# GNN and expert layer: the layer norm folded into a centred W_gnn and a scaled adjacency, with W_gnn's remainder on GpSimd

## What was changed

The mean and the scale of the first layer norm move off x. x is transposed as loaded. TensorE sums W_gnn's columns (ones times W_gnn, in fp32) after the first group of edges, VectorE takes the mean of each column off W_gnn in place, ScalarE rounds it to `wgh`, and GpSimd forms `wgl`. The row scale `rstd` is applied where the transposed adjacency leaves PSUM. The row statistics and roots move to the last blocks and into the adjacency stage. The first product runs its eight matmuls that need only `wgh` ahead of block 3, and its last third behind that block's first group; half of the last product moves behind the first adjacency transposes. W1's load is issued with the other loads.

```diff
 # SyncE: W1 is loaded into stage[1] with the other loads; W3 still waits for wg_lo
 # GpSimd, ahead of the other work that follows its constants
+            def gnn_weight_rest(k):
+                g.wait_ge(S["wg_hi"], k + 1)
+                g.tensor_tensor(wgl[:, k, :], stage[0][:, k * D:(k + 1) * D], wgh[:, k, :].bitcast(F32),
+                                ALU.subtract).then_inc(S["wg_lo"], 1)
+            for k in range(K):
+                gnn_weight_rest(k)
 # ScalarE
-                act.wait_ge(S["d_wg"], 16)
                 for k in ks:
+                    act.wait_ge(S["wg_mid"], k + 1)
                     act.copy(wgh[:, k, :], stage[0][:, k * D:(k + 1) * D]).then_inc(S["wg_hi"], 1)
-                act.activation(xn1[:, t % 2, :], x_sb[:, t, :], ACT.Identity, scale=rstd[:, t:t + 1],
-                               bias=bias_n[:, t:t + 1]).then_inc(S["xn_done"], 1)
-                    round_hi(u, aTh[:, u[1], :], tbank(u)[:, :])
+                    if u in (("a", 0, 0), ("a", 2, 0), ("a", 4, 0)):
+                        act.wait_ge(S["rstd_done"], 1 + u[1] // 2)
+                    act.wait_ge(S["tr_ready"], T.index(u) + 1)
+                    act.activation(aTh[:, u[1], :], tbank(u)[:, :], ACT.Copy, scale=rstd[:, u[1]:u[1] + 1])\
+                       .then_inc(S["tr_hi"], 1)
 # TensorE
-                pe.wait_ge(S["xn_done"], t + 1)
-                v = xn1[:, t % 2, :].rearrange("r (k p) -> r k p", k=K)
+                pe.wait_ge(d_x[t], 16)
+                v = x_sb[:, t, :].rearrange("r (k p) -> r k p", k=K)
+            def column_sums():
+                pe.wait_ge(S["tr_done"], 1)
+                pe.wait_ge(S["d_wg"], 16)
+                for k in range(K):
+                    ins = pe.matmul(bank[7][:, :], ones[:, :], stage[0][:, k * D:(k + 1) * D], start=k == 0, stop=k == K - 1)
+                ins.then_inc(S["wg_sum"], 1)
 # x_product
-                    k = m // 3
-                    a, w = ((nTh, wgh), (nTl, wgh), (nTh, wgl))[m % 3]
+                    k, term = (m // 3, m % 3) if t else (m // 2, m % 2) if m < 2 * K else (m - 2 * K, 2)
+                    if t == 0 and term == 0:
+                        pe.wait_ge(S["wg_hi"], k + 1)
+                    if t == 0 and term == 2:
+                        pe.wait_ge(S["wg_lo"], k + 1)
+                    a, w = ((nTh, wgh), (nTl, wgh), (nTh, wgl))[term]
...
-            BETWEEN = {1: [(0, None), (1, None)], 3: [(0, i) for i in range(6)] + [(2, None)]}
-            for t in range(1, NT - 1):
-                BETWEEN[2 * t + 2] = [(t, 0), (t, 1), (t, 2)] + ([(t + 2, None)] if t + 2 < NT else [])
-                BETWEEN[2 * t + 3] = [(t, 3), (t, 4), (t, 5)]
+            BETWEEN = {2: [(2, None)]}
+            for t in range(1, NT):
+                BETWEEN[2 * t + 1] = ([(0, 4), (0, 5)] if t == 1 else []) + [(t, 0), (t, 1), (t, 2)] + ([(t + 2, None)] if t + 2 < NT else [])
+                BETWEEN[2 * t + 2] = [(t, 3), (t, 4), (t, 5)]
+            BETWEEN[NB - 1] = [(NT - 1, 0)]
+            x_transposes(0)
+            x_transposes(1)
             for g, (t0, size, _) in enumerate(GROUPS):
+                if g == 1:
+                    column_sums()
+                if t0 == 3 * BT:
+                    for sixth in range(4):
+                        x_product(0, sixth)
...
-            for sixth in range(6):
-                x_product(NT - 1, sixth)
+            x_product(NT - 1, 1)
+            x_product(NT - 1, 2)
...
             a_transposes(("a", 0, 0))
             a_transposes(("a", 1, 0))
+            for sixth in range(3, 6):
+                x_product(NT - 1, sixth)
 # VectorE
+            def gnn_weight_centred(k):
+                w = stage[0][:, k * D:(k + 1) * D]
+                v.scalar_tensor_tensor(w, bank[7][:, :], -1.0 / D, w, ALU.mult, ALU.add).then_inc(S["wg_mid"], 1)
             parts(1, 1)
-            x_stats((0, 1)).then_inc(S["std_req"], 1)
             onehots(2)
             parts(2, 0)
+            v.wait_ge(S["offs_done"], 1)
+            windows(0)
+            windows(1)
             move(2)
             parts(2, 1)
+            windows(2)
 # VectorE, in the loop over blocks
                 if q == 0:
-                    v.wait_ge(S["offs_done"], 1)
-                    windows(0)
-                    roots(0)
-                    x_stats((2, 3)).then_inc(S["std_req"], 1)
-                    windows(1)
-                    windows(2)
-                if q == 1:
-                    for k in range(K):
-                        gnn_weight_rest(k)
-                    roots(1)
-                if q == 2:
-                    x_stats((4, 5))
-                if q == 3:
-                    x_stats((6, 7)).then_inc(S["std_req"], 1)
-                if q == 4:
-                    roots(2)
+                    v.wait_ge(S["wg_sum"], 1)
+                    for k in range(K):
+                        gnn_weight_centred(k)
+                if q == 12:
+                    x_stats((0, 1)).then_inc(S["std_req"], 1)
+                if q == 15:
+                    roots(0)
...
-                    tr_rest(u, aTl[:, u[1], :], tbank(u)[:, :], aTh[:, u[1], :])
+                    v.scalar_tensor_tensor(aTl[:, u[1], :], tbank(u)[:, :], rstd[:, u[1]:u[1] + 1],
+                                           aTh[:, u[1], :].bitcast(F32), ALU.mult, ALU.subtract).then_inc(S["tr_done"], 1)
+                    if u == ("a", 1, 0):
+                        x_stats((2, 3)).then_inc(S["std_req"], 1)
+                        roots(1)
```

More of the change, by code:

```diff
@@ L124, in gnn_ffn @@
         stage = [at(f"stage{i}", [P, K * D], F32, st_at + 8 * KB * i) for i in range(2)]
-        xn1 = at("xn1", [P, 2, D], F32, st_at + 8 * KB)
         xn2 = at("xn2", [P, HT, D], F32, st_at)
@@ L134, in gnn_ffn @@
         ident = sb("ident", [P, P], F32)
-        ones_at = region("ones_region", 512)
-        ones = at("ones", [P, P], F32, ones_at)
-        minus = at("minus", [P, P], F32R, ones_at)
+        ones = sb("ones", [P, P], F32)
+        minus = sb("minus", [P, P], F32R)
         epsb = sb("epsb", [P, 1], F32)
@@ L163, in gnn_ffn @@
         rstd = sb("rstd", [P, NT], F32)
-        bias_n = sb("bias_n", [P, NT], F32)
         NGR = HT * 5
@@ L191, in gnn_ffn @@
                    c_ident0 c_ident c_ones c_iota c_adj c_tie0 c_tie c_exp0 c_exp1 c_exp c_expand c_kwin
-                   prep gdiag_done tr_ready tr_hi tr_done c_table c_minus taken wg_hi wg_lo std_req std_done xn_done
+                   prep gdiag_done tr_ready tr_hi tr_done c_table c_minus taken wg_sum wg_mid wg_hi wg_lo std_req std_done rstd_done
                    hw_ready hw_hi hw_lo split_hi split_lo nbody_done
-                   edge_copied w1_done parts_done onehot_done c_shift base_ready based offs_done spanned norm_ready stat_done rest_done
+                   edge_copied w1_done parts_done onehot_done c_shift base_ready based offs_done spanned stat_done rest_done
                    mov_ready grp_done add_done g_shift g_in g_rest g_out g_add
@@ L213, in gnn_ffn @@
         LO = [u for u in T if u != "base" and u[0] != "lgT"]
-        ROUND = {2: [("x", 0), ("x", 1)], 4: [("x", 2), ("hw", 0)], 5: [("x", 3)]}
+        ROUND = {0: [("x", 0), ("x", 1)], 2: [("x", 2)], 3: [("hw", 0)], 4: [("x", 3)]}
         for t in range(4, NT):
-            ROUND[2 * t - 1] = [("x", t)]
-        for t in range(1, 6):
[L220 to L226, removed]
+            ROUND[2 * t - 2] = [("x", t)]
+        for t in range(1, 7):
+            ROUND[2 * t + 3] = [("hw", t)]
+        TAKE = {1: [("x", 0), ("x", 1)], 3: [("x", 2)], 4: [("hw", 0)]}
+        for t in range(3, NT):
+            TAKE[2 * t - 1] = [("x", t)]
+        for t in range(1, 6):
+            TAKE[2 * t + 4] = [("hw", t)]
         TAKEN = [u for q in sorted(TAKE) for u in TAKE[q]]
-        NORMALIZE = {1: [0, 1], 3: [2, 3], 5: [4], 7: [5], 9: [6], 11: [7]}
         A = [("gnn", t) for t in range(NT)]
@@ L284, in _ @@
             sp.dma_start(biasb[:, :], bias_gnn.rearrange("(a n) -> a n", a=1).broadcast_to([P, D])).then_inc(small, 16)
+            sp.dma_start(stage[1][:, :].rearrange("p (e a) -> p e a", e=E),
+                         w1.rearrange("e (p k) h -> p e (k h)", k=K)).then_inc(S["d_w1"], 16)
             sp.wait_ge(S["wg_lo"], K)
@@ L288, in _ @@
                          w3.rearrange("e (p k) h -> p e (k h)", k=K)).then_inc(S["d_w3"], 16)
-            sp.wait_ge(S["tr_ready"], T.index(("x", NT - 1)) + 1)
-            sp.dma_start(stage[1][:, :].rearrange("p (e a) -> p e a", e=E),
-                         w1.rearrange("e (p k) h -> p e (k h)", k=K)).then_inc(S["d_w1"], 16)
             sp.wait_ge(S["split_lo"], K)
@@ L331, in spans @@
             def spans():
+                g.wait_ge(S["stat_done"], 2 * 8)
                 g.wait_ge(S["edge_copied"], 4)
@@ L491, in _ @@
                     remainder(use)
-                if q == 12:
+                if q == 1:
+                    gnn_weight_rounded(range(K))
```

(67 more changed lines are left out.)

## The program it belongs to

```python
def reference(x, src, dst, edge_weight, W, bias, Wr, br, Wgate, bgate, W1, W3, W2):   # x: 1024 x 512, 16384 edges
    HW = layernorm(x) @ W                                  # (x - mean) / sqrt(var + 1e-5), W: 512 x 512
    out = segment_sum(edge_weight[:, None] * HW[dst], src, 1024)
    x = x + relu(out + bias)
    xf = layernorm(x)
    tw = routing_weights(xf, Wr, br, Wgate, bgate)         # 1024 x 16
    out = 0
    for e in range(16):
        out = out + tw[:, e:e+1] * ((silu(xf @ W1[e]) * (xf @ W3[e])) @ W2[e])
    return x + out
```

## Baseline

| what | before |
|---|---|
| time, median of 3 runs (lowest to highest) | 217.48 us (217.38 to 218.02) |
| the profiled execution's own time, its span | 217.56 us, 215.8 us |
| busy: PE, DVE, ACT, POOL | 193.8, 147.3, 97.7, 37.6 us |
| chain that ended last, shares by engine | PE 85%, DVE 11%, issue 1%, ACT 1% |

### One profiled run, no edit

The page is one execution under the profiler, slowest core; times in us unless marked ns, Lnnn a source line. Parts: engine busy times, 40 slices in busy tenths (PEclk is TensorE's granted clock), DMA queues, the critical chain, the costliest instruction groups (busy, mean ns, idle before and its releaser), DMA issues.

```text
span 215.8 us, 3460 instructions
## 1 busy us (share of the span) xinstructions
PE 193.8 (90%) x1227; PEld 156.5 (73%) x1227; DVE 147.3 (68%) x321; ACT 97.7 (45%) x236; POOL 37.6 (17%) x94
## 2 busy tenths in 40 slices
PE   2323699999999998999999999999999999999993
PEld 1113578788888786888888888688886788786882
DVE  7997998999997843333329895789727896155222
ACT  7848889999999422424220012251224710132100
POOL 8650000000000028994000000860000000000000
PEclk9999999999999999999999999999999999999999
DMA  4940330000002300050000000000000002200022
GB/s 173 383 122 2 102 97 0 3 0 3 2 3 80 116 6 0 6 192 0 0 0 3 0 0 0 0 3 0 0 0 0 5 0 97 97 0 3 0 97 97
DMA packets 5969, 9.12 MB, mean 42 GB/s; under 512 B 1344, under 2 KB 1728, under 8 KB 5952
## 3 DMA queue, kind: packets, MB, share of 16 engines
q1 hardware_dynamic: 5808, 8.83, 12.1%
q10 hardware_dynamic: 144, 0.07, 0.1%
HBM read 6.80 MB, written 2.10 MB: 41 GB/s over the span
## 4 chain that ended last, share of the span: by engine, by line
PE 85%; DVE 11%; issue 1%; ACT 1%; DVEq 0%
PE bank L601 21%; PE bank L732 21%; PE bank L657 11%; PE bank L697 11%; PE bank L818 10%; PE bank L725 3%; DVE statn L951 2%; PE bank L762 2%; DVE stats L978 2%; PE bank L803 1%; PE bank L627 1%; DVE wgl L964 1%; DVE onehot L941 1%; DVE moving L999 1%; PE bank L773 1%
## 5 line engine op out<-in xcount | busy, mean ns | idle before, releaser
L467 ACT ACTIVATE statn<-onehot,w_res 128x128 bf16<-128x128 bf16 x128 | 39.4, 409 | 0.5 <-DVE onehot L941 0.3
L697 PE MATMUL bank<-moving,statn 128*128 128x72 bf16 (+19 forms) x464 | 33.9, 226 | 5.7 <-DVE moving L999 4.9
L697 PEld LDWEIGHTS bank<-moving,statn 128*128 128x128 bf16 x464 | 27.3, 104 | 14.0 <-DVE moving L999 7.5
L732 PE MATMUL bank<-hwh,aTh 128*128 128x512 f32 x64 | 26.0, 407 | 1.0 <-DVE aTl L913 1.0
L913 DVE TENSOR_TENSOR aTl<-bank,aTh 128x512 fp32r<-128x512 f32 x16 | 10.5, 688 | 22.2 <-ACT aTh L396 22.2
L732 PE MATMUL bank<-hwl,aTh 128*128 128x512 f32 x64 | 25.1, 393 | 0.0
L732 PE MATMUL bank<-hwh,aTl 128*128 128x512 f32 x64 | 24.9, 390 | 0.0
L951 DVE TENSOR_TENSOR statn<-onehot,w 128x1024 bf16<-128x1024 bf16 x32 | 21.4, 697 | 0.1
L396 ACT CAST aTh<-bank 128x512 fp32r<-128x512 f32 x16 | 8.9, 587 | 23.3 <-PE bank L725 23.2
L992 DVE TENSOR_TENSOR adj<-adj,bank 128x272 f32 (+15 forms) x35 | 15.2, 435 | 3.8 <-PE bank L697 3.2
L529 ACT ACTIVATE silu<-bank 128x512 f32<-128x512 f32 x8 | 4.8, 598 | 25.3 <-PE bank L601 25.3
(11 more groups left out here) (164 smaller groups left out, 388.0 us busy)
## 6 DMA issues: line engine op xcount, KB each, us to landing
x_sb<-in_x_dram SPq DMA_DIRECT2D x8, 256.0 KB, 6.5
out_dram<-y_sb SPq DMA_DIRECT2D x8, 256.0 KB, 2.0
stage<-in_L_gnn_W_dram SPq DMA_DIRECT2D x1, 1024.0 KB, 6.1
stage<-in_L_ffn_W_dram SPq DMA_DIRECT2D x1, 1024.0 KB, 5.1
biasb<-in_L_gnn_bias_dram SPq DMA_DIRECT2D x1, 256.0 KB, 5.2
dst_i<-in_dst_dram ACTq DMA_DIRECT2D x1, 64.0 KB, 2.2
src_i<-in_src_dram SPq DMA_DIRECT2D x1, 64.0 KB, 2.0
ew<-in_edge_weight_dram SPq DMA_DIRECT2D x1, 64.0 KB, 2.0
```

Source lines behind the costliest of these rows:

```text
L467: ins = act.activation(statn[:, b % 3, 2, i, :], onehot[:, b, i, :], ACT.Copy, scale=w_res[:, 1, b * BT + i:b * BT + i + 1])
L697: ins = pe.matmul(bank[2 + g % HB][:, first + a:first + b], statn[:, q % 3, part, t % BT, :], moving[:, t % MR, a:b], start=part == 0 and ...
L732: ins = pe.matmul(abank(("gnn", t))[:, :], a[:, cb, s * P:(s + 1) * P], bb[:, cb, :], start=first and m == 0, stop=last and m == 2)
```

## Expected

VectorE's queue was taken to bound the kernel until 27.78 us, TensorE almost without a break afterwards. Savings of 3.6, 1.9, 1.1 and 1.0 us sum to 7.6, against 0.1 allowed for column sums: 210.0 us, range 207.5 to 213.0.

## Timing with the edit

Faster: a run takes 3.1% less time than it did.

The changed kernel took 211.13 us (median of 4 runs, 210.76 to 214.91; before, beside it, 217.75): ratio 0.969, 95% interval 0.966 to 0.972, so 6.6 us faster. The run of 214.91 us was in a slower state, and the ratio is taken without it. The profiled execution took 210.84 us (span 209.1). The chain of waits before TensorE's dense stretch answers to the earlier trace rows; columns as there.

A forecast was written before the change was run, and what follows sets the result against it.

The forecast's parts named there:

- VectorE's early queue: VectorE's work before block 3's first group: net 3.6 us shorter, so that group should start near 24 us, not 27.78.
- the three pairs of statistics and the four subtractions: Work leaving VectorE's early queue: three pairs of row statistics at 1.20 us each, four W_gnn remainders at 2.50 us together.
- four centring passes: Work added to VectorE's early queue: four passes as wide as the remainder subtractions, put at the same 2.50 us.
- Eight matmuls ahead of block 3: Eight of the first product's twelve matmuls run in TensorE's idle time before block 3's first group, saving 1.9 us.
- the clock: With column sums and transposes ahead, TensorE should reach its upper clock level sooner, worth about 1.1 us.
- The last wait filled: The last product's second half fills TensorE's 1.0 us wait for the first adjacency remainder.
- The column sums: Four fp32 products on TensorE from near 10.5 us, expected 5 to 6 us, wanted by VectorE near 16.5; 0.1 us allowed.
- The strongest way to a slower kernel: Cold 9.5 us sums, centring 4 us late, GpSimd's remainder delaying the first product: about 218.5 us; slower given 0.04.

## Review

### Why the prediction was right in its time, and where its steps missed

The forecast was 210.0 us (207.5 to 213.0); 211.1 was measured. The main cause of the gain is that VectorE's early queue got shorter, so that TensorE's unbroken stretch, from the first edge group of block 3 on, begins 3.2 us earlier (24.56 against 27.78 us), and that eight matmuls of the first product run ahead of it in time TensorE had idle, which also brings it into that stretch at its upper clock level; together these give 6.7 us. Either one undone alone costs: with the row statistics back in the early queue the kernel took 214.8 us against 210.9, with the eight matmuls put behind that group 215.0.

**VectorE's early queue, forecast 3.6 us shorter: 3.2 us, but by other terms.** More came off than the three pairs of statistics and the four subtractions at their bare durations: with aggregates, roots, the wait for the rounded weights and weighting passes that GpSimd's small bookkeeping had lengthened before (0.89 and 0.94 us; it now stands later), it was about 8.5 us, and VectorE's pauses are 0.3 us shorter besides. Against that stand four centring passes, 2.48 us as forecast, and 3.1 us that the prediction did not have at all: the passes beside GpSimd's subtractions, 1.21, 1.23 and 3.32 us where 0.68, 0.68 and 1.28 are usual. Two misses, 2.5 us one way and 3.1 us the other, nearly cancelled, so that this term came out close by luck. With the remainder on VectorE again the passes were back to 0.68 and 1.28 us and the kernel was 1.05 us faster than the changed one: the move to GpSimd by itself is a loss. With the remainder not formed they were as short, and while GpSimd cleared the tile there, at 8.66 to 10.57 us, writing only, a one-hot pass of VectorE beside it kept its 0.68 us. This is what the Trainium skill, "SBUF — State Buffer", section "Who interferes with whom", states: a VectorE instruction with two SBUF inputs contends with a GpSimd instruction that reads SBUF, not with one that only writes it, and the pair of ports that they share is an exclusive lock. The trace agrees: both inputs of these passes lie in SBUF, the two weighting passes took 1.0 us more each, and of GpSimd's four subtractions (6.34 us) the first took 1.27 us and the others 1.7 us each, so that both engines were held up. VectorE's sums into `adj` among them, whose second input lies in PSUM, kept their 0.2 us.

**Eight matmuls ahead of block 3, 1.9 us, and the clock, 1.1 us: 1.9 and 1.5 us.** From block 3's first group to block 4's, 6.07 us before (27.78 to 33.85) became 4.38 (24.56 to 28.94), in which TensorE also did 1.47 us of the next product and 0.30 us of a remainder: 3.5 us in all. 1.9 are the matmuls; the first group took 0.70 in place of 1.10 us and the six matmuls 1.47 in place of 2.53. The step that missed is how TensorE came to its upper level. The forecast gave it to the column sums and transposes ahead. TensorE did run all the sums at the upper level in the traced run (eight passes in 3.67 us), but after them and three groups it stood idle from 16.24 to 19.26 us, and the granted clock fell to the lower one. TensorE of the changed kernel by stretch (stretch in us, its length, busy us and instructions, granted clock, DMA share, GB/s):

```profile
16.00:18.00 2.00, 0.24 (x7) 1.00 0.43 130
18.00:20.00 2.00, 0.74 (x14) 0.73 0.03 10
20.00:22.00 2.00, 2.00 (x12) 0.50 0.05 12
22.00:24.00 2.00, 1.61 (x7) 0.91 0.01 4
```

During the matmuls ahead of block 3 it rose again, at about 22.3 us, and they paid the lower level where TensorE would have waited for VectorE anyway (its operands were ready at 24.5). With the eight matmuls behind the group they ran at 0.43 us each on the path, 3.4 us, and the group and the matmul between ran slow too (0.4 and 0.3 us): that kernel lost 4.1 us and not 1.9.

**The last wait filled, 1.0 us: 1.15 us by itself, 0.4 us net.** Putting the second half of the last product back ahead of the transposes cost 1.15 us. But the end of the block loop has a new wait. The chain there runs through six of VectorE's sums, where it ran through TensorE before; the first and the last of them:

```profile
69.32 0.44 DVE adj L1012
...
72.84 0.48 DVE adj L1012
...
73.65 1.16 PE bank L743 x8
74.81 1.37 PE bank L667 x6
76.18 2.83 PE bank L750 x12
```

and the first adjacency product in the kernel before:

```profile
83.22 3.02 PE bank L732 x12
```

In the new order the four groups of the last block follow one another without the product's matmuls that stood between some of them before, so that they can come faster than VectorE adds them; that this is the cause was not tested. From block 4's first group to the first adjacency product the changed kernel gained 0.4 us: the lead grew from 3.2 + 3.5 = 6.7 us to 83.22 - 76.18 = 7.0 us.

**Not in the sum: 0.4 us lost in the adjacency stage.** From its first product to the last store's sum the kernel takes 128.8 us in place of 128.4. The transposes wait twice, 0.5 us in all, for `aTl`, behind VectorE's row statistics, which now stand there. With the statistics early this stretch took 128.2 us and the chain shows no such wait.

**The column sums, 5 to 6 us with 0.1 us allowed: 3.67 us, and nobody waited for them.** The sums started at 10.65 us, as forecast, but at the upper level. Their length varies with the moment at which the clock rises: with the remainder on VectorE they started at 9.50 us, went at 0.85 us a pass at first and took 5.5 us, and VectorE did not wait for them there either. The strongest way to a slower kernel, cold sums and GpSimd's remainder holding up the first product, did not come; the remainder was ready when its four matmuls came at 25.57 us. GpSimd's cost came by another door, VectorE's own instructions.

Sum: 3.2 + 3.5 + 0.4 - 0.4 = 6.7 us, as the spans say (215.8 to 209.1). The earlier load of W1 was not tried alone; the sum leaves nothing for it.

### What to carry to other kernels

Work moved from a full VectorE to an idle GpSimd isn't free for VectorE: before moving it, look at what VectorE runs beside it, and count the lengthening of its two-input passes against the pass that is saved (here 3.1 us lost for 2.5 saved). When one engine's queue starts another's unbroken stretch, every instruction ahead of that start counts (here three pairs of statistics moved it by 3.8 us), and work with early inputs belongs into the second engine's wait; here that also brought back its clock in time. After moving work from between the last groups to fill a wait behind them, look for a new wait among those groups: of the 1.0 us forecast here 0.4 us was left.

### What the runs showed of the hardware

- GpSimd fp32 subtractions that read SBUF lengthened VectorE's bf16 two-input passes from 0.64 to 1.66 us each (pairs of 1.28 and 3.32 us) and took 1.6 us each themselves; GpSimd's clearing of a tile did not lengthen the one-hot pass beside it (0.68 us).
- A wait inside one engine's start-up can cost its clock: TensorE went from its upper level (2.4 GHz, column sums at 0.43 us a pass) to the lower (1.2 GHz, granted clock 0.50) while it stood waiting for VectorE's first sum into `adj`, in the changed kernel (3.0 us) and in the one without the remainder (2.7 us); in the one with the remainder on VectorE, where that wait was 1.8 us, it stayed up. The four runs without the remainder lie 2.5 us apart in two pairs (207.8 and 210.3 us), with mean granted clocks of 1.00 and 0.984.
- In the profile of the kernel before the granted clock reads 1.00 from the start, while the six matmuls at 28.88 us took 2.53 us and the next six 1.46. There the level of the first stretch is read from matmul durations.
